# Expert slots in tiles of 128 and 64 rows, with a joint stationary operand for the 64-row tile

## The edit

An expert's 192 slots are cut into tiles of 128 and 64 rows instead of 96 and 96. For the 128-row tile the down product still takes three matmuls for each tile m. For the 64-row tile the hi columns and the lo columns of the activations lie side by side and form one stationary operand of 128 columns; two matmuls, with the hi and the lo weights, give rows 0 to 63 (from the hi activations) and rows 64 to 127 (from the lo activations) of one PSUM bank. ScalarE scales the upper half into `ot`, as before, and a new VectorE instruction at the end of the step multiplies the lower half by the weight and adds it. This keeps all four products of parts for that tile. The lo activations are made by two VectorE instructions for each m instead of one. The token lists are turned into `gtok` and `tokc` once for all experts, so two small VectorE instructions of each step fall away; and GpSimd's loop over the experts is written out.

```diff
-HC = CAP // 2
+CA, CB = P, CAP - P
+ROWS = (CA, CB)
...
-        actC = c_("actC", [P, 2, 2, 3, CAP], F32R)
+        actC = c_("actC", [P, 2, 3, 2 * CAP], F32R)
...
-            for e in range(2):
-                gather_rows(e + 2, e)
-                add_rows(e, e)
-            with pool.Fori(0, E // 2 - 2) as it:
-                for p in range(2):
-                    gather_rows(2 * it + 4 + p, p)
-                    add_rows(2 * it + 2 + p, p)
-            add_rows(E - 2, 0)
-            add_rows(E - 1, 1)
+            for e in range(E):
+                if e + 2 < E:
+                    gather_rows(e + 2)
+                add_rows(e)
...
-                for c in range(2):
-                    act.wait_ge(s_cd, 2 * e + c + 1)
-                    nc.scalar.activation(ot[:, par, c, :], PS[0:HC, 4 + c, :], ACT.Copy,
-                                         scale=wcol[:, par, c:c + 1]).then_inc(s_ot, 1)
+                act.wait_ge(s_cd, 2 * e + 1)
+                nc.scalar.activation(ot[:, par, 0, :], PS[:, 4, :], ACT.Copy, scale=wcol[:, par, 0:1]).then_inc(s_ota, 1)
+                act.wait_ge(s_cd, 2 * e + 2)
+                nc.scalar.activation(ot[0:CB, par, 1, :], PS[0:CB, 5, :], ACT.Copy,
+                                     scale=wcol[0:CB, par, 1:2]).then_inc(s_otb, 1)
...
                 v.tensor_scalar(wcol[:, par, :], xg[:, par, :, bass.ds(e + H, 1)].rearrange("p c o -> p (c o)"),
-                                tg[0:HC, 1:2], None, ALU.mult).then_inc(s_wc, 1)
-                v.tensor_tensor(tokc[:, par, :], list_T[:, bass.ds(e, 1), :].rearrange("p e c -> p (e c)"),
-                                last_skip[:, :], ALU.add).then_inc(s_wc, 1)
-                if more2:
-                    row_index(e + 2, par)
+                                tg[:, 1:2], None, ALU.mult).then_inc(s_wc, 1)
...
                 def lo_act(m):
                     dve.wait_ge(s_ahi, 3 * e + m + 1)
-                    v.tensor_tensor(actC[0:MT[m], par, 1, m, :], acC[0:MT[m], m, :],
-                                    actC[0:MT[m], par, 0, m, :].bitcast(F32), ALU.subtract).then_inc(s_alo, 1)
+                    v.tensor_tensor(actC[0:MT[m], par, m, CAP:CAP + CB], acC[0:MT[m], m, CA:CAP],
+                                    actC[0:MT[m], par, m, CA:CAP].bitcast(F32), ALU.subtract)
+                    v.tensor_tensor(actC[0:MT[m], par, m, 2 * CA:2 * CAP], acC[0:MT[m], m, 0:CA],
+                                    actC[0:MT[m], par, m, 0:CA].bitcast(F32), ALU.subtract).then_inc(s_alo, 1)
...
                 if more:
                     for k in range(2, 7):
                         lo_w(e + 1, 1 - par, k)
+                dve.wait_ge(s_otb, e + 1)
+                v.scalar_tensor_tensor(ot[0:CB, par, 1, :], PS[CB:2 * CB, 5, :], wcol[0:CB, par, 1:2], ot[0:CB, par, 1, :],
+                                       ALU.mult, ALU.add).then_inc(s_ot2, 1)
...
                 if not isinstance(e, int) or e > 0:
-                    pe.wait_ge(s_ot, 2 * e)
+                    pe.wait_ge(s_ota, e)
+                    pe.wait_ge(s_ot2, e)
...
-                def part(c, ms):
-                    for m in ms:
-                        r = MT[m]
-                        for pa, pb in ((0, 0), (0, 1), (1, 0)):
-                            last = mm(PS[0:HC, 4 + c, :], actC[0:r, par, pa, m, c * HC:(c + 1) * HC],
-                                      w_part(par, pb, WGU + m * H, H, r), start=(m == 0 and pa == pb), stop=(m == 2 and pa == 1))
-                    return last
-                for m in range(2):
+                def part(m):
+                    r = MT[m]
+                    w = [w_part(par, pb, WGU + m * H, H, r) for pb in range(2)]
+                    for pa, pb in ((0, 0), (0, 1), (1, 0)):
+                        first = mm(PS[:, 4, :], actC[0:r, par, m, pa * 2 * CA:pa * 2 * CA + CA], w[pb],
+                                   start=(m == 0 and pa == pb), stop=(m == 2 and pa == 1))
+                    for pb in range(2):
+                        rest = mm(PS[:, 5, :], actC[0:r, par, m, CA:2 * CA], w[pb],
+                                  start=(m == 0 and pb == 0), stop=(m == 2 and pb == 1))
+                    return first, rest
+                for m in range(3):
                     pe.wait_ge(s_alo, 3 * e + m + 1)
-                    for c in range(2):
-                        part(c, [m])
-                pe.wait_ge(s_alo, 3 * e + 3)
-                for c in range(2):
-                    part(c, [2]).then_inc(s_cd, 1)
+                    first, rest = part(m)
+                first.then_inc(s_cd, 1)
+                rest.then_inc(s_cd, 1)
```

More of the change, by code:

```diff
@@ L47 @@
 CAP = 192
-HC = CAP // 2
+CA, CB = P, CAP - P
+ROWS = (CA, CB)
+SLOTS = (slice(0, CA), slice(CA, CAP))
 TOPK, NG, TOPG = 6, 8, 3
@@ L112, in build @@
         minus_half = keep("minus_half", [P, KH], F32)
-        last_skip = keep("last_skip", [HC, 2], F32)
+        last_skip = keep("last_skip", [CB, 1], F32)
+        tokc = keep("tokc", [P, 2, E], U32)
         gates = keep("gates", [P, 2], F32)
@@ L226, in build @@
         c_ = region(xs_at)
-        xg = c_("xg", [HC, 2, 2, RW], F32)
-        slot_list = c_("slot_list", [2 * E, HC], F32)
-        list_T = c_("list_T", [HC, E, 2], F32)
+        xg = c_("xg", [P, 2, 2, RW], F32)
+        slot_list = c_("slot_list", [E, CAP], F32)
         xT = c_("xT", [P, 2, KH, 2, CAP], F32R)
-        gtok = c_("gtok", [HC, 2, 2], U32)
+        gtok = c_("gtok", [P, 2, E], U32)
         suC = c_("suC", [P, 3, CAP], F32)
@@ L235, in build @@
         c_ = region(hTg_at)
-        actC = c_("actC", [P, 2, 2, 3, CAP], F32R)
+        actC = c_("actC", [P, 2, 3, 2 * CAP], F32R)
         xlC = c_("xlC", [P, 3, 2, CAP], F32)
-        ot = c_("ot", [HC, 2, 2, H], F32)
-        wcol = c_("wcol", [HC, 2, 2], F32)
-        tokc = c_("tokc", [HC, 2, 2], U32)
+        ot = c_("ot", [P, 2, 2, H], F32)
+        wcol = c_("wcol", [P, 2, 2], F32)
         lastS = c_("lastS", [2 * E, H], F32)
@@ L301, in build @@
         s_cxlc, s_cg = sem("x_lo_part_copied"), sem("expert_gateup_summed")
+        s_xz = sem("absent_slots_cleared")
         s_cgu, s_csu, s_cac = sem("expert_gateup_done"), sem("expert_silu"), sem("expert_product")
         s_ahi, s_alo, s_cd = sem("expert_act_hi"), sem("expert_act_lo"), sem("expert_down_done")
-        s_ot, s_wc = sem("expert_out_ready"), sem("slot_weights_ready")
+        s_ota, s_otb, s_ot2 = sem("expert_out_first_ready"), sem("expert_out_rest_hi_part"), sem("expert_out_rest_ready")
+        s_wc = sem("slot_weights_ready")
         s_add = sem("rows_added")
@@ L421, in _ @@
             sp.wait_ge(s_rows, 64)
-            sp.dma_start(slot_list[:, :], slot_token.rearrange("(r p) o -> r (p o)", p=HC)).then_inc(s_lc, 16)
+            sp.dma_start(slot_list[:, :], slot_token.rearrange("(e s) o -> e (s o)", s=CAP)).then_inc(s_lc, 16)
             b2_store(NGRP - 2, 0)
@@ L426, in store_last @@
             def store_last(e, par):
-                wait_apart(sp, s_ot, 2 * (e + 1))
-                sp.dma_start(last_rows[bass.ds(e, 1), :], ot[HC - 1:HC, par, 1, :]).then_inc(s_last[par], 16)
+                wait_apart(sp, s_ot2, e + 1)
+                sp.dma_start(last_rows[bass.ds(e, 1), :], ot[CB - 1:CB, par, 1, :]).then_inc(s_last[par], 16)
             for e in (2, 3):
@@ L442, in _ @@
                 sp.dma_start(lastS[o:o + E - 1, :], last_rows[0:E - 1, :]).then_inc(s_ll, 16)
-            sp.wait_ge(s_ot, 2 * E)
+            sp.wait_ge(s_ot2, E)
             for o in (0, E):
-                sp.dma_start(lastS[o + E - 1:o + E, :], ot[HC - 1:HC, 1, 1, :]).then_inc(s_ll, 16)
+                sp.dma_start(lastS[o + E - 1:o + E, :], ot[CB - 1:CB, 1, 1, :]).then_inc(s_ll, 16)
         @block.gpsimd
@@ L471, in _ @@
             pool.wait_ge(s_const, 3)
-            pool.affine_select(out=last_skip[:, 1:2], in_=last_skip[:, 1:2], compare_op=ALU.not_equal,
-                               fill=float(SKIP), base=-(HC - 1), pattern=[[0, 1]], channel_multiplier=1)
+            pool.affine_select(out=last_skip[:, :], in_=last_skip[:, :], compare_op=ALU.not_equal,
+                               fill=float(SKIP), base=-(CB - 1), pattern=[[0, 1]], channel_multiplier=1)
             pool.iota(e_slot[:, :], [[CAP, E]], base=1, channel_multiplier=0,
@@ L534, in _, with gather_rows @@
                                             oob_is_err=False).then_inc(s_disp, 16)
[L536 to L540, removed]
-                for c in range(2):
[L542 to L545, removed]
-                                            bounds_check=T - 1, oob_is_err=False).then_inc(s_xg[par], 16)
+            def gather_rows(e):
+                par = e % 2
+                if e > 1:
+                    pool.wait_ge(s_wc, e - 1)
+                    pool.wait_ge(s_tx, e - 1)
+                for c, n in enumerate(ROWS):
+                    pool.indirect_dma_start(xg[0:n, par, c, :], None, token_rows,
```

(78 more changed lines are left out.)

## What the kernel has to compute

```python
E, M, H, C = 64, 352, 512, 192
slot = flat * C + jnp.minimum(pos, C - 1)
buf = jnp.zeros((E * C, H), x.dtype).at[slot].set(x[tok]).reshape(E, C, H)
g = jnp.einsum('ech,emh->ecm', buf, Wg)
u = jnp.einsum('ech,emh->ecm', buf, Wu)
out = jnp.einsum('ecm,ehm->ech', jax.nn.silu(g) * u, Wd).reshape(E * C, H)
yk = out[slot].reshape(T, K, H)
y = jnp.sum(yk * topk_w[..., None].astype(yk.dtype), axis=1)
shared = jax.nn.silu(x @ Sg.T) * (x @ Su.T) @ Sd.T
return (y + shared).reshape(B, S, H)
```

## The kernel as it stood

| | before |
|---|---|
| time, median of 3 runs | 1200.98 us (1200.88 to 1203.48) |
| profiled execution, span | 1199.7 us |
| PE busy | 1139.8 us (95%), 7221 matmuls |
| DVE busy | 867.0 us (72%) |
| ACT busy | 735.6 us (61%) |
| POOL busy | 497.6 us (41%) |
| chain that ended last | PE 81%, POOL 8%, issue 4%, DVE 2%, DMA 2%, ACT 1% |
| down products of the experts (L1552) | 1152 matmuls |

### One profiled run, no edit

The page is one execution under the profiler, slowest core; times in us unless marked ns, Lnnn a source line. Parts: engine busy times, 40 slices in busy tenths (PEclk is TensorE's granted clock), DMA queues, the critical chain, the costliest instruction groups (busy, mean ns, idle before and its releaser), DMA issues.

```text
span 1199.7 us, 25556 instructions
## 1 busy us (share of the span) xinstructions
PE 1139.8 (95%) x7221; PEld 1002.3 (84%) x7222; DVE 867.0 (72%) x1935; ACT 735.6 (61%) x1499; POOL 497.6 (41%) x457
## 2 busy tenths in 40 slices
PE   4999979999999699999999999999999999999992
PEld 4788866999999688889888898888988889888881
DVE  7687754764323288888888888888888888888861
ACT  3222243222211278888888888888888888888851
POOL 4444310007777324444344443444434444344423
PEclk9999989999999899999999999999999999999997
DMA  4453250114435168888788888888888888898838
GB/s 173 149 186 121 88 208 24 54 54 133 133 125 143 50 214 273 256 259 260 242 270 261 255 261 247 271 255 257 260 248 272 257 258 263 246 272 258 258 48 140
DMA packets 70511, 240.03 MB, mean 200 GB/s; under 512 B 13391, under 2 KB 15567, under 8 KB 61582
## 3 DMA queue, kind: packets, MB, share of 16 engines
q1 hardware_dynamic: 38446, 169.60, 42.1%
q0 software_dynamic: 32032, 70.01, 23.3%
HBM read 193.25 MB, written 48.46 MB: 201 GB/s over the span
## 4 chain that ended last, share of the span: by engine, by line
PE 81%; POOL 8%; issue 4%; DVE 2%; DMA 2%; ACT 1%; SPq 0%; POOLq 0%; DVEq 0%; ACTq 0%
PE PS L1535 24%; PE PS L1552 22%; PE PS L1537 11%; POOL slot_token L532 7%; PE PS L1284 5%; PE PS L1286 5%; PE PS L1285 5%; PE PS L1477 4%; PE PS L1431 2%; PE PS L1390 1%; PE PS L1314 1%; PE PS L1341 1%; DMA rows<-x_rows 1%; PE PS L1382 1%; POOL out L577 1%
## 5 line engine op out<-in xcount | busy, mean ns | idle before, releaser
L1535 PE MATMUL PS<-xT,parts 128*128 128x384 f32 (+1 forms) x1536 | 433.4, 353 | 0.0
L1537 PE MATMUL PS<-xT,parts 128*128 128x192 f32 (+1 forms) x1536 | 386.8, 252 | 0.0
L559 POOL DMA_INDIRECT out<-ot,tokc x128 | 186.1, 1454 | 382.7 <-ACT ot L741 349.0
L1190 DVE TENSOR_TENSOR parts<-raw,parts 128x704 fp32r<-128x704 f32 (+2 forms) x448 | 336.8, 797 | 2.1 <-ACT parts L680 0.3
L680 ACT ACTIVATE parts<-raw 128x704 fp32r<-128x704 f32 (+2 forms) x448 | 299.9, 711 | 4.2 <-PE PS L1431 4.2
L1535 PEld LDWEIGHTS PS<-xT,parts 128*128 128x128 f32 (+1 forms) x1536 | 275.1, 179 | 11.3
L1552 PE MATMUL PS<-parts,actC 128*96 128x512 f32 (+1 forms) x1152 | 280.9, 397 | 0.0
L1537 PEld LDWEIGHTS PS<-xT,parts 128*128 128x128 f32 (+1 forms) x1536 | 278.5, 181 | 2.8
L1552 PEld LDWEIGHTS PS<-parts,actC 128*96 128x96 f32 (+1 forms) x1152 | 181.2, 162 | 71.9 <-DVE actC L1232 0.5
L544 POOL DMA_INDIRECT xg<-token_rows,gtok x128 | 134.5, 1051 | 66.7 <-issue 38.4
L532 POOL DMA_INDIRECT slot_token<-tok_id,slot_of x96 | 96.7, 1007 | 138.8 <-DVE slot_of L1111 109.9
(11 more groups left out here) (206 smaller groups left out, 1482.1 us busy)
## 6 DMA issues: line engine op xcount, KB each, us to landing
raw<-wgu SPq DMA_DIRECT2D x64, 1408.0 KB, 6.1
raw<-wdA SPq DMA_DIRECT2D x64, 512.0 KB, 6.6
raw<-wdB SPq DMA_DIRECT2D x64, 192.0 KB, 8.0
xrow<-x_rows SPq DMA_DIRECT2D x8, 1024.0 KB, 6.2
token_rows<-rows SPq DMA_DIRECT2D x4, 1152.0 KB, 12.0
raw<-ctxT SPq DMA_DIRECT2D x4, 1024.0 KB, 10.1
out<-xrow SPq DMA_DIRECT2D x8, 512.0 KB, 2.8
out<-fb POOLq DMA_DIRECT2D x8, 512.0 KB, 12.0
```

What stands on the lines that cost most here:

```text
L559: pool.indirect_dma_start(out, bass.IndirectOffsetOnAxis(ap=tokc[:, par, c:c + 1], axis=0), ot[:, par, c, :], None, bounds_check=T - 1, oo ...
L1190: v.tensor_tensor(w_part(par, 1, lo, n, r), raw[0:r, par * WE + lo:par * WE + lo + n], w_part(par, 0, lo, n, r).bitcast(F32), ALU.subtract ...
L1535: mm(PS[0:r, b0 + u, 0:2 * CAP], w_part(par, 0, lo, r), xT[:, par, k, :, :].rearrange("p t n -> p (t n)"), start=(k == 0), stop=False)
L1537: last = mm(PS[0:r, b0 + u, 0:CAP], w_part(par, 1, lo, r), xT[:, par, k, 0, :], start=False, stop=(k == KH - 1))
```

## Forecast, written ahead of the run

It took VectorE to replace TensorE as the limit, its loop closing at 11.35 us instead of a step of 11.53: 64 x 0.18 = 12 us less, so 1189 us, range 1173 to 1206.

## On the chip

Slower: a run takes 3.2% more time than it did.

| | before | after |
|---|---|---|
| time, median | 1200.93 us (1200.49 to 1203.48, 4 runs) | 1238.5 us (1237.37 to 1240.69, 4 runs) |
| ratio after / before | | 1.0318 (95% interval 1.0306 to 1.033) |
| profiled execution, span | 1199.7 us | 1235.7 us |
| PE busy | 1139.8 us (95%), 7221 matmuls | 1172.9 us (95%), 7030 matmuls |
| DVE busy | 867.0 us (72%) | 917.1 us (74%) |

The account below looks back on a forecast made before the run.

Parts of the forecast that it names:

- 15 down matmuls instead of 18: TensorE, expert step: three fewer down matmuls leave it needing 10.9 us in a step, waiting for VectorE in each.
- The down product's saving: TensorE, expert step: three matmuls at 4.39 / 18 us make 0.73 us, taken as 0.6 us because stationary operands get wider.
- VectorE would become the limit: Expert step: VectorE gets 0.7 us more work, with only 0.87 us of waiting for TensorE to absorb it.
- new multiply-and-add: VectorE, each step: 512 columns from PSUM, about 0.68 us from start to start.
- the split of the lo activations: VectorE, each step: three more instruction starts, estimated at 0.07 us each.
- VectorE's loop: Expert step: closes at 11.35 us, between 11.25 us if small terms go well and 11.45 us at worst.
- the worst case: VectorE's loop in a step: 11.53 + 0.7 - 0.77, written as 11.45 us.
- The forecast way to the other side: VectorE's new add waits for ScalarE's late last scaling, delaying a weight chunk: 0.3 us a step, 11.65 us loop, 1209 us.

## Looking back

### Why the prediction was wrong

The forecast was 1189 us (1173 to 1206), faster with a chance of 0.74; measured were 1238.5 us, slower by 3.2%.

- The main cause of the slowdown is the transposes of the next expert's tokens, a part that the forecast left out of its sum. Cutting the slots into 128 and 64 rows makes them alternate between 128-row and 64-row contractions, and TensorE stops at each change. Eight of them take 1.78 us in a step, 0.61 us before; that is 1.17 us x 64 = 75 us more, with the same 768 moving columns. With the order alone changed, so that four 128-row transposes come first and four 64-row ones after, they take 0.91 us and the kernel takes 1196.03 us instead of 1238.5. With all eight taken over 128 partitions they take 0.79 us and the kernel 1195.95 us. With four 64-row transposes put among the 96-row ones of the kernel before, and nothing else, it rose from 1200.33 to 1270.11 us (one run). The price of a change comes from the reordering, (1.78 - 0.91) / 6 = 0.145 us, and gives the rest: a step has eight changes, seven among the transposes and one to the down product, and 8 x 0.145 = 1.16 us.
- The Trainium skill, TensorEngine Tiling (Array Packing), lists 64 rows as another tiling mode than 128 rows under Available Configurations, and says under Key Properties: "Changing tiling mode (not just tile) drains the TensorE". If the mode follows from the rows of the operand, which the page doesn't state, 96 and 128 rows share one and 64 rows don't. The traces agree with that reading: in the kernel before, the down product contracts over 128 rows in its first two tiles m and over 96 in the third, and its 18 matmuls took 4.22 us, 0.234 us each, without a gap; only the changes to and from 64 rows cost, about 0.145 us each. The page gives no price. That a drain is what the stops are is its word; the traces show the stops.
- The step that failed: the forecast took 15 down matmuls instead of 18, with a wider stationary operand, for all that changed on TensorE, so that it would need 10.9 us in a step and wait for VectorE. It needed 12.09 us and VectorE waited for it. The change also altered the shape of the transposes, and the sum has no term for them.
- The down product's saving came out as forecast (0.6 us forecast, 4.22 - 3.63 = 0.59 us measured), but not for the reason given, that wider stationary operands make a matmul dearer. Most matmuls start 0.23 us after the one before with 96 and with 128 columns alike, so three fewer save 0.69 us; about 0.1 us went to the start of the product and to a wait for VectorE's lo activations before its third tile. That part is luck.
- That VectorE would become the limit holds only once the transposes are mended, and it was sized well there. Its new multiply-and-add takes 0.67 us from start to start (0.68 forecast), the split of the lo activations 0.13 + 0.20 us instead of 0.26, that is 0.07 us more each time (0.07 forecast). With the transposes over 128 partitions VectorE's loop closed in 11.43 us (11.35 forecast; the forecast's terms add up to 11.46, which it wrote as 11.45 and called the worst case) and TensorE waited for it. The time of that kernel, 1195.95 us, lies in the forecast's range, but it is another kernel than the one forecast. Cutting VectorE's new add from 512 to 8 columns took that kernel from 1195.95 to 1183.85 us. In the changed kernel itself VectorE isn't the limit: it waits 0.61 us in a step for the transposed tokens.
- The forecast way to the other side, ScalarE's scaling coming late for VectorE's add, is not seen: in the 11.43 us loop of that kernel ScalarE's second scaling ends at 814.08 us and the add starts at 814.59 us, when the weight chunks before it are done.
- The sum closes: +75 us of transposes and -0.59 x 64 = -38 us of down products make +37 us; +37.6 us were measured. With all transposes over 128 partitions the change brings 4.4 us (ratio 0.9957), since VectorE's added work eats most of what TensorE saves.

### What to carry to other kernels

When a tile size changes, list every TensorE instruction whose contraction gets a new number of rows, the transposes too, and see what stands next to what: a tile of 64 rows beside tiles of 96 or 128 cost 0.145 us at each change here, while the number of moving columns stayed the same. Where both are needed, put equal ones side by side (here two loops exchanged, 42 us), or contract over cleared rows. Look for such stops in the distances between starts: the profile's mean length of these matmuls rose only from 246 to 292 ns, TensorE counted as busy for 95% of the span in both kernels, and no wait was named, while the distance rose from 0.076 to 0.22 us. The idle time before the weight loads shows them too: 0.6 us before, 32.9 us after, in the same 540 us of the run.

### What was new about the hardware

- A transpose in a row of equal ones takes on average 0.076 us with 96 columns (0.61 us for eight, up to the start of the next product) and 0.10 us with 128 (0.79 us). Beside one of another row count, 128 or 96 against 64, a pair of them took 0.44 us (1.78 / 4) and 0.42 us (1.68 / 4).
- The change is dear in both directions: 0.26 us from the 128-row load to the 64-row load behind it, 0.20 us from the 64-row load to the next of 128 rows.
- A stationary operand of 128 columns made matmuls of 512 moving columns no dearer than one of 96: 0.225 to 0.235 us from start to start in the groups that waited for nothing, against 0.234 us on average. The whole products, 3.63 / 15 = 0.242 us and 4.22 / 18 = 0.234 us, differ by waits and starts.
- A change between 96 and 128 rows cost nothing that the rows show: 18 down matmuls with both took 4.22 us, 0.234 us each.
